# Causal mask of the first layer: set to zero by GpSimd behind the exponentials instead of added by TensorE ahead of them

## The chip, the cores and the metric

The kernel runs on one core of one Trainium2 chip. The metric is the device time of one launch, in microseconds; lower is better. A core has TensorE (PE, with PEld for its weight loads), VectorE (DVE), ScalarE (ACT), GpSimd (POOL) and SyncE (SP), each with an instruction stream of its own that runs in order; streams meet only at semaphores.

## What is computed

Two transformer layers with adaptive layer norm on `x` of 8 x 512 x 256 (8 batches of 512 tokens), each an attention and a mixture of experts. Only the attention of the first layer is touched: 16 heads of 16 in 4 groups that share keys and values, and causal.

```
scores = jnp.einsum('bhqd,bhkd->bhqk', q, k) * (1.0 / np.sqrt(d))
causal = jnp.triu(jnp.ones((s, s), dtype=bool), k=1)
scores = jnp.where(causal[None, None, :, :], -jnp.inf, scores)
attn = jax.nn.softmax(scores, axis=-1)
out = jnp.einsum('bhqk,bhkd->bhqd', attn, v)
```

Behind it come, per batch, the gated residual, a second layer norm, the router (6 of 64 experts), the shared expert, and a scatter of the token rows into slots of experts.

## The kernel before

`layer_zero` (L264) writes one stream per engine by hand. The work is cut into 32 **units** (batch, group of 4 heads) and each unit into 4 **chunks** of 128 keys; the queries of a chunk are the columns from the chunk's own block to the end, 512, 384, 256 or 128 of them (`cols`, L416). A batch has 16 chunks. Each chunk also carries two **ticks** (32 per batch) in which all engines do the side work of neighbouring batches: `side_work(p, t)` does, during the attention of batch p, the second half of batch p-1 (residual, norm, router), the routing, the scatter and the shared expert of batch p-2, and the projections of the batches p+1 and p+2.

For a chunk and each of its 4 heads j the steps are these.

- `max_scores` (L1110), for the unit two ahead: scores with queries on the partitions, plus a product of the identity with `mask_q` that adds -1e30 to the future part of the diagonal block. DVE takes the maximum over all keys (`reduce_max`, L785). The maxima of a unit are turned (`turn_max`), split into three bf16 rows (`split`, L792) and brought by three DMAs of SP (`max_rows`, L433) into `qs` as extra rows.
- `key_scores` (L1120): scores turned, keys on the partitions, with the maxima subtracted by those extra rows, plus a product of the identity with `mask_k` that adds -1e30 to the future part of the diagonal block. They go into one of three banks `st`.
- ACT writes `exp` of the bank to `pt[:, s % 2, j]` in SBUF (L749) and increments `exp_done`.
- `values` (L1133): when `exp_done` says that all four heads of the chunk are there, PE multiplies values and weights into `pv`; a column of ones in `vb` gives the sum of the weights. ACT evacuates `pv` once a unit (L668), just behind the exponentials of the next unit's first chunk, whose `values` wait for it.

PE's loop (from L1233) has a fixed order: a maximum product and a key product in turn, four times, the key products being heads 2 and 3 of this chunk and heads 0 and 1 of the next, side work in the middle and at the end, then `values` of this chunk.

POOL has no part in the attention before. Its stream (from L528) holds only side work: `root` (L546, the reciprocal root of the norms, ticks 15 and 20), the residual and the gates (L595, L602, L611, L616, ticks 8, 10, 20, 22), the splits of the projections (`rest` L582, ticks 29 to 31, and `parts` L587, ticks 1 to 3), `add_shared` (L567, tick 12), large DMAs that zero a table (L543, ticks 1, 4, 14, 19, 24, 29, 32 in all), and 24 indirect DMAs a batch that scatter token rows (L559, two a tick in ticks 11 to 22). SP stores the `parts` as stacks at tick 4 (L488 to L492), eleven DMAs, and its `max_rows` for the next unit follow them.

Of the kernel before, what the change touches and what calls it, by code (L numbers as in the profile page):

```python
# [53 lines left out]
def setup(nc, mem, A):  # L54
# [2 lines left out]
    mem.ident = sb("ident", [P, P], F32)  # L57
    mem.identb = sb("identb", [P, P], BF16)
    mem.mask_q = sb("mask_q", [P, P], BF16)
    mem.mask_k = sb("mask_k", [P, P], BF16)  # L60
    mem.before = sb("before", [P, P], BF16)
    mem.onesb = sb("onesb", [P, P], BF16)
    mem.modT = sb("modT", [P, 2, 6 * CC, B], F32)
# [20 lines left out]
    with ExitStack() as c:  # L84
# [38 lines left out]
        @block.gpsimd  # L123
        def _(pool):
            g = nc.gpsimd
            n = 0
            for t, v in ((mem.ident, 0.0), (mem.identb, 0.0), (mem.mask_q, 0.0), (mem.mask_k, 0.0),
                         (mem.before, 1.0), (mem.onesb, 1.0), (mem.memr, 0.0)):
                g.memset(t[:], v).then_inc(consts, 1)
                n += 1  # L130
            pool.wait_ge(consts, n)

            for t in (mem.ident, mem.identb):
                g.affine_select(out=t[:, :], in_=t[:, :], compare_op=ALU.not_equal, fill=1.0, base=0,
                                pattern=[[-1, P]], channel_multiplier=1).then_inc(consts, 1)

            g.affine_select(out=mem.mask_q[:, :], in_=mem.mask_q[:, :], compare_op=ALU.is_ge, fill=NEG, base=0,
                            pattern=[[-1, P]], channel_multiplier=1).then_inc(consts, 1)

            g.affine_select(out=mem.mask_k[:, :], in_=mem.mask_k[:, :], compare_op=ALU.is_ge, fill=NEG, base=0,  # L140
                            pattern=[[1, P]], channel_multiplier=-1).then_inc(consts, 1)

            g.affine_select(out=mem.before[:, :], in_=mem.before[:, :], compare_op=ALU.is_gt, fill=0.0, base=0,
                            pattern=[[1, P]], channel_multiplier=-1).then_inc(consts, 1)

        @block.scalar
        def _(s):

            s.wait_ge(small, 32)
            nc.scalar.activation(c_e[:, :, :], c_in[:, :, :], ACT.Exp, scale=-1.0).then_inc(act, 1)  # L150
            q = s.dma_start
            q(mem.wq0[:, :, :].rearrange("p c (h d) -> p c h d", d=16)[:, 0], A["L0_attn_Wq"].rearrange("h (c p) d -> c p h d", p=P)[0]).then_inc(loaded, 16)
            q(mem.wq0[:, :, :].rearrange("p c (h d) -> p c h d", d=16)[:, 1], A["L0_attn_Wq"].rearrange("h (c p) d -> c p h d", p=P)[1]).then_inc(loaded, 16)
            for w, n in ((mem.wk0, "k"), (mem.wv0, "v")):
                for cc in range(CC):
                    q(w[:, :, :].rearrange("p c (h d) -> p c h d", d=16)[:, cc], A[f"L0_attn_W{n}"].rearrange("h (c p) d -> c p h d", p=P)[cc]).then_inc(loaded, 16)
            with nc.allow_non_contiguous_dma(reason="small"):

                for g in range(4):
                    for j in range(4):  # L160
                        q(mem.bq0[64 * (g % 2) + j:64 * (g % 2) + j + 61:4, g // 2:g // 2 + 1],
                          A["L0_attn_bq"][4 * g + j, :].rearrange("(d o) -> d o", o=1)).then_inc(loaded, 16)
                q(mem.bk0[:, :], A["L0_attn_bk"].rearrange("h d -> (h d)").rearrange("(p o) -> p o", o=1)).then_inc(loaded, 16)
            q(mem.bv0[:, :], A["L0_attn_bv"].rearrange("h d -> (h d)").partition_broadcast(P)).then_inc(loaded, 16)
            q(mem.gbias[0][:, :], A["L0_ffn_gate_bias"].partition_broadcast(P)).then_inc(loaded, 16)
            q(mem.gbias[1][:, :], A["L1_ffn_e_bias"].partition_broadcast(P)).then_inc(loaded, 16)
            q(mem.wmem[:, 0:1], A["L1_attn_memory_weight"].partition_broadcast(P)).then_inc(memw, 16)
            s.wait_ge(consts, 7)
            for j in range(2):
                q(mem.memr[64 * j:64 * j + 64, j, 0:64], A["L1_attn_memory"]).then_inc(loaded, 16)  # L170
                q(mem.memr[64 * j:64 * j + 64, j, 64:65], A["L1_attn_memory_norm"]).then_inc(loaded, 16)

            s.wait_ge(memw, 16)
            nc.scalar.activation(mem.wmem[:, 1:2], mem.wmem[:, 0:1], ACT.Exp, scale=-1.0).then_inc(act, 1)
# [36 lines left out]

        @block.tensor
        def _(t):
            t.wait_ge(consts, 12)
            t.wait_ge(dve, 3)
            for l in range(2):
                for cc in range(CC):
# [46 lines left out]
def layer_zero(nc, mem):  # L264
# [20 lines left out]
    with ExitStack() as c:  # L285
# [3 lines left out]
        def sem(n):  # L289
            return mem.sem(f"l0_{n}")  # L290
# [4 lines left out]
        def carve(words):  # L295
# [88 lines left out]

        ld = [sem(f"ld{k}") for k in range(NBUF)]
        mrow = [sem(f"mrow{k}") for k in range(NBUF)]
        mx_done, items, st_done, exp_done, pv_done, m_turned, m_copied, m_split, evac, o_turned, quotients, finished = (
            sem(n) for n in ("mx", "items", "st", "exp", "pv", "mT", "mcopy", "msplit", "evac", "oT", "quot", "fin"))
        init, cleared, zeroed, wq_ok, vset, own, pown, up_ld = (
# [139 lines left out]
        def _(pool):  # L529
# [22 lines left out]
            def scatter(z, first, count):  # L552
# [5 lines left out]
                for n in range(first, first + count):  # L558
# [2 lines left out]
                                         in_=hb[:, z % 2, n // K, :], in_offset=None,  # L561
                                         bounds_check=SLOTS[0], oob_is_err=False).then_inc(sent[z % 2], 16)

            def add_shared(z):
                pool.wait_ge(g_gated, QB * z + QB)
                for i in range(QB):
                    last = TT(xb[:, z % 2, i], xb[:, z % 2, i], gated[:, i], ALU.add)  # L567
                last.then_inc(base_ok, 1)
# [74 lines left out]
            for p in range(B):  # L643
                for t in range(TICKS):
                    side_work(p, t)
            for t in (8, 10, 15):
                side_work(B, t)
            scatter(B - 2, 0, 12)
# [450 lines left out]
        def _(t_):  # L1099
# [20 lines left out]
            def key_scores(g, j):  # L1120
                if g == U * QB:
                    return
                u, s = g // QB, g % QB
                k, n = u % NBUF, g * 4 + j
                lo_, hi_ = cols(s)
                if s == 0 and j == 0:
                    wait(mrow[k], 48 * (u // NBUF + 1))
                if n >= 3:
                    wait(exp_done, n - 2)
                mm(st[:, n % 3, lo_:hi_], ks[k][0:KR, s * P:(s + 1) * P], qs[k][0:KR, j, lo_:hi_], start=True, stop=False)  # L1130
                mm(st[:, n % 3, lo_:lo_ + P], mem.identb[:, :], mem.mask_k[:, :], start=False, stop=True).then_inc(st_done, 1)  # L1131

            def values(u, s):  # L1133
                k = u % NBUF
                lo_, hi_ = cols(s)
                wait(exp_done, 4 * (u * QB + s) + 4)
                if s == 0 and u:
                    wait(evac, u)
                for j in range(4):
                    last = mm(pv[32 * j:32 * j + VW, lo_:hi_], vb[k][:, s, :], pt[:, s % 2, j, lo_:hi_], start=(s == 0), stop=(s == QB - 1))  # L1140
                last.then_inc(pv_done, 1)
# [1673 lines left out]
```

## Time and profile before

| | us |
|---|---|
| median of 3 runs | 2693.32 |
| lowest and highest | 2693.11, 2697.5 |
| the profiled execution | 2693.15 |
| its span, first to last instruction | 2691.4 |

The profile is of one execution. A row of a timeline gives start, duration, engine, line, operation, output and input, and how many instructions are merged; in brackets stand the idle time ahead of it and what ended it. Durations of PE overlap, since its matmuls are pipelined. The attention of layer 0 lies between about 119 us and 814 us of the span.

### The profile page before, as it was taken

To read this page: it belongs to the slowest core of one execution; us is meant where nothing else is said; L and a number is where in the kernel's file an instruction comes from. 1 tells how busy PE (TensorE), PEld (TensorE's weight loads), DVE (VectorE), ACT (ScalarE), POOL (GpSimd) and SP (SyncE) were. 2 spreads that over 40 slices of the span, in tenths; PEclk is the share of its full clock that TensorE was granted. 3 is DMA by queue.
4 is the path that set the end of the run, shared out by engine and by line. 5 is a ranking of instruction groups with operands and counts; after the bars stand their busy time and mean duration, and the time that the engine had idled before them with its cause. 6 is when DMAs were issued, how large, how long until landed. Compare 5 with 4: busy or idle time off the path is not lost. (4 is left out here: it accounts for less than half of the span.)

```text
span 2691.4 us, 41627 instructions
## 1 busy us (share of the span) xinstructions
PE 1997.2 (74%) x12156; PEld 974.9 (36%) x12157; DVE 1807.4 (67%) x4129; ACT 1287.8 (48%) x2820; POOL 1213.7 (45%) x1484
## 2 busy tenths in 40 slices
PE   4576887788776499993558788888878888876590
PEld 1233444444443388882212222222222222222360
DVE  3345767777768355554548888888978787875374
ACT  1254444445342166661136766666656657562130
POOL 1212556654656400003443546656574826145582
PEclk7788898999897799997569999898989889997795
DMA  3445554553227577774473222323232312223366
GB/s 107 135 144 171 176 182 157 170 164 113 81 82 233 151 218 218 218 217 138 108 269 86 74 75 85 92 65 87 61 85 62 86 33 61 60 83 104 72 98 202
DMA packets 337548, 338.00 MB, mean 126 GB/s; under 512 B 92652, under 2 KB 300643, under 8 KB 337370
## 3 DMA queue, kind: packets, MB, share of 16 engines
q1 hardware_dynamic: 282154, 223.58, 28.4%
q0 software_dynamic: 43264, 107.56, 13.7%
q10 hardware_dynamic: 11952, 4.71, 0.6%
q8 instruction: 84, 1.38, 0.2%
q14 instruction: 94, 0.77, 0.1%
HBM read 172.41 MB, written 178.31 MB: 130 GB/s over the span
## 5 line engine op out<-in xcount | busy, mean ns | idle before, releaser
L2035 DVE TENSOR_REDUCE negmax_l<-side_l 128x1 f32<-128x512 f32 x1024 | 673.7, 681 | 202.5 <-PE side_l L2377 199.7
L1999 ACT ACTIVATE we<-st_l 128x512 f32<-128x512 f32 x1024 | 552.2, 595 | 326.5 <-PE st_l L2389 321.4
L2377 PE MATMUL side_l<-we 48*128 48x512 bf16 x1024 | 362.2, 419 | 73.7 <-DVE negmax_l L2035 58.8
L2389 PE MATMUL st_l<-we 51*128 51x512 bf16 x1024 | 342.9, 415 | 93.5 <-DMA we<-mparts_l 84.6
L790 DVE TENSOR_REDUCE negmax_l<-side_l 128x1 f32<-128x384 f32 (+3 forms) x512 | 241.1, 483 | 193.0 <-PE side_l L1118 188.8
L749 ACT ACTIVATE wall<-st_l 128x256 f32<-128x256 f32 (+3 forms) x512 | 200.0, 435 | 248.4 <-PE st_l L1131 243.2
L2397 PE MATMUL pv_l<-we 128*32 128x512 f32 x2048 | 304.2, 668 | 12.7 <-ACT we L1872 11.0
L1117 PE MATMUL side_l<-wall 96*128 96x384 bf16 (+3 forms) x512 | 167.1, 329 | 83.8 <-DVE negmax_l L790 61.3
L559 POOL DMA_INDIRECT xs_d<-hb_l,gidx x192 | 195.7, 1019 | 72.7 <-issue 56.0
L1694 POOL DMA_INDIRECT we<-ys_d,gidx x192 | 190.0, 989 | 45.7 <-issue 41.6
L2377 PEld LDWEIGHTS side_l<-we 48*128 48x128 bf16 x1024 | 75.1, 96 | 361.0 <-DVE negmax_l L2035 234.0
L1130 PE MATMUL st_l<-wall 99*128 99x256 bf16 (+3 forms) x512 | 167.6, 330 | 47.1 <-DMA wall<-mparts_l 40.1
L1706 POOL TENSOR_TENSOR mrest_l<-mcopy_l,mparts_l 16x128 f32<-16x128 f32 x64 | 28.3, 443 | 384.1 <-ACT mcopy_l L1882 383.8
L1367 DVE COPY xT_e<-ps_x_e 128x512 f32<-128x512 f32 x128 | 82.6, 686 | 159.4 <-PE ps_x_e L1324 159.4
L1718 POOL DMA_INDIRECT xs_d<-hb_l,sidx_l x128 | 131.2, 1025 | 41.3 <-issue 37.8
L1829 POOL MEMSET half_l<- 128x4 f32 x1 | 0.1, 102 | 328.1 <-POOLq L2753 328.1
L1343 PE MATMUL ps_h_e<-xT_e,wr_e 128*128 128x128 f32 x1024 | 131.1, 282 | 12.7 <-ACT wr_e L1391 12.1
L1343 PEld LDWEIGHTS ps_h_e<-xT_e,wr_e 128*128 128x128 f32 x1024 | 120.8, 194 | 36.0 <-issue 35.5
L1391 ACT ACTIVATE wr_e<-wall 128x256 f32 x256 | 85.4, 404 | 89.8 <-issue 49.2
L1356 PE MATMUL ps_y_e<-wall,aT_e 128*128 x512 | 121.3, 380 | 0.3 <-ACT aT_e L1406 0.3
L1164 PE MATMUL misc_l<-wall 128*128 128x256 f32 (+1 forms) x320 | 101.2, 458 | 27.2 <-DVE mrest_l L801 14.0
L1118 PE MATMUL side_l<-mask_q,identb 128*128 128x128 bf16 x512 | 121.0, 237 | 0.0
(420 smaller groups left out, 4003.8 us busy)
## 6 DMA issues: line engine op xcount, KB each, us to landing
xs_d<-zrow_l POOLq DMA_DIRECT2D x32, 1024.0 KB
xin_e<-xs_d SPq DMA_DIRECT2D x64, 512.0 KB, 4.3
ys_d<-y_e SPq DMA_DIRECT2D x64, 512.0 KB, 3.2
wall<-q_stack SPq DMA_DIRECT2D x32, 384.0 KB
we<-q_stack SPq DMA_DIRECT2D x128, 96.0 KB
acc_d<-hb_l POOLq DMA_DIRECT2D x2, 4608.0 KB, 35.2
wall<-in_L_ffn_w_experts SPq DMA_DIRECT2D x8, 1024.0 KB, 9.6
wall<-in_L_ffn_w_experts SPq DMA_DIRECT2D x16, 512.0 KB, 7.3
```

What stands on the lines that cost most here:

```text
L559: g.indirect_dma_start(out=mem.xs_d[0:SLOTS[0] + 1, :], out_offset=bass.IndirectOffsetOnAxis(ap=mem.gidx[:, z * QB + n // K, n % K:n % K + ...
L749: act(pt[:, s % 2, j, lo_:hi_], st[:, (g * 4 + j) % 3, lo_:hi_], ACT.Exp, scale=scale).then_inc(exp_done, 1)
L790: V.tensor_reduce(negmax[:, u % 2, j, s:s + 1], side[:, n % 3, 0:(s + 1) * P], axis=AX.X, op=ALU.max, negate=True).then_inc(items, 1)
L1117: mm(side[:, n % 3, 0:w_], qs[k][0:RD, j, s * P:(s + 1) * P], ks[k][0:RD, 0:w_], start=True, stop=False)
L1130: mm(st[:, n % 3, lo_:hi_], ks[k][0:KR, s * P:(s + 1) * P], qs[k][0:KR, j, lo_:hi_], start=True, stop=False)
L1343: op = mm(ps_h[:, h, q, :], wr[:, k, 2 * h + q, cc * P:(cc + 1) * P], xT[:, 2 * h + q, cc * P:(cc + 1) * P], start=(cc == 0), stop=(cc == ...
L1694: g.indirect_dma_start(out=yk[:, r, :], out_offset=None, in_=mem.ys_d[0:SLOTS[0] + 1, :], in_offset=bass.IndirectOffsetOnAxis(ap=mem.gidx[ ...
L1999: act(pt[:, s % 2, ORDER[o], :], st[:, (g * 4 + o) % 3, :], ACT.Exp, scale=scale).then_inc(exp_done, 1)
L2035: V.tensor_reduce(negmax[:, u % 2, max_col(j), s:s + 1], side[:, n % 3, :], axis=AX.X, op=ALU.max, negate=True).then_inc(items, 1)
L2377: mm(side[:, n % 3, :], qs[k][r:r + RD, h, s * P:(s + 1) * P], ks[k][r:r + RD, :], start=True, stop=True).then_inc(mx_done, 1)
L2389: mm(st[:, n % 3, :], ks[k][r:r + KR, s * P:(s + 1) * P], qs[k][r:r + KR, h, :], start=True, stop=True).then_inc(st_done, 1)
L2397: last = mm(pv[32 * j:32 * j + VW, :], vb[k][:, s, :], pt[:, s % 2, j, :], start=(s == 0), stop=(s == QB - 1))
```

## The change

The tile `mask_k` and its product on PE go away, so a bank `st` now keeps plain shifted scores in the future part. POOL gets `mask_future`: for each chunk, when all four exponentials are written, it sets the future part of the diagonal block of the four heads to zero in `pt`, with four selects of 128 x 128. It is called in POOL's stream behind the side work of each even tick. `values` waits for it with a new semaphore, `masked`. The setup loses a memset and a select, and two counts waited for there are lower.

```
-            g.affine_select(out=mem.mask_k[:, :], in_=mem.mask_k[:, :], compare_op=ALU.is_ge, fill=NEG, base=0,
-                            pattern=[[1, P]], channel_multiplier=-1).then_inc(consts, 1)
...
-            s.wait_ge(consts, 7)
+            s.wait_ge(consts, 6)
...
-            t.wait_ge(consts, 12)
+            t.wait_ge(consts, 10)
...
+            def mask_future(n):
+
+                s = n % QB
+                lo_, _ = cols(s)
+                pool.wait_ge(exp_done, 4 * n + 4)
+                for j in range(4):
+                    last = g.affine_select(out=pt[:, s % 2, j, lo_:lo_ + P], in_=pt[:, s % 2, j, lo_:lo_ + P], compare_op=ALU.is_ge, fill=0.0,
+                                            base=0, pattern=[[1, P]], channel_multiplier=-1)
+                last.then_inc(masked, 1)
...
             for p in range(B):
                 for t in range(TICKS):
                     side_work(p, t)
+                    if t % 2 == 0:
+                        mask_future(p * G * QB + t // 2)
...
-                mm(st[:, n % 3, lo_:hi_], ks[k][0:KR, s * P:(s + 1) * P], qs[k][0:KR, j, lo_:hi_], start=True, stop=False)
-                mm(st[:, n % 3, lo_:lo_ + P], mem.identb[:, :], mem.mask_k[:, :], start=False, stop=True).then_inc(st_done, 1)
+                mm(st[:, n % 3, lo_:hi_], ks[k][0:KR, s * P:(s + 1) * P], qs[k][0:KR, j, lo_:hi_], start=True, stop=True).then_inc(st_done, 1)
...
                 wait(exp_done, 4 * (u * QB + s) + 4)
+                wait(masked, u * QB + s + 1)
```

## Rows read from the trace of the kernel before

**Rows 1.** The page's part 1: busy time of each engine, share, instructions

```profile
PE 1997.2 (74%) x12156; PEld 974.9 (36%) x12157; DVE 1807.4 (67%) x4129; ACT 1287.8 (48%) x2820; POOL 1213.7 (45%) x1484
```

**Rows 2.** Timeline of PE: `values`, the first two chunks and the last

```profile
121.55 1.06 PE L1140 MATMUL pv_l<-wall 128*32 128x512 f32 x8
124.22 0.85 PE L1140 MATMUL pv_l<-wall 128*32 128x384 f32 x8
...
812.98 0.42 PE L1140 MATMUL pv_l<-wall 128*32 128x128 f32 x8 [0.42 <-ACT wall L749]
```

**Rows 3.** Stretches: length, busy time of each engine, clock, DMA share, GB/s

```profile
381.00:468.00 87.00, 68.76 (x463) 37.99 (x463) 64.26 (x177) 37.96 (x87) 53.56 (x59) 0.88 0.50 162
```

**Rows 4.** Timeline of PE: `values` of c0, c11, c12, and the next c0

```profile
373.33 1.06 PE L1140 MATMUL pv_l<-wall 128*32 128x512 f32 x8 [0.29 <-ACT wall L668]
...
437.28 0.42 PE L1140 MATMUL pv_l<-wall 128*32 128x128 f32 x8
...
445.66 1.66 PE L1140 MATMUL pv_l<-wall 128*32 128x512 f32 x8
...
469.15 1.06 PE L1140 MATMUL pv_l<-wall 128*32 128x512 f32 x8 [0.34 <-ACT wall L668]
```

**Rows 5.** Timeline of POOL in the same batch

```profile
373.79 2.27 POOL L587 TENSOR_TENSOR wall<-wall 128x512 bf16<-128x512 f32 x2 [5.64 <-ACT wall L722]
...
398.32 1.05 POOL L559 DMA_INDIRECT xs_d<-hb_l,gidx  x1 [3.34 <-DVE gidx L945]
...
407.20 4.32 POOL L567 TENSOR_TENSOR xb_l<-xb_l,gated_l 128x256 f32<-128x256 f32 x4 [3.95 <-DVE gated_l L1002]
...
416.96 0.94 POOL L543 DMA_DIRECT2D xs_d<-zrow_l  x1
...
421.89 1.05 POOL L548 TENSOR_TENSOR rstd_l<-mv_l,half_l 128x4 f32<-128x4 f32 x1 [1.42 <-DVE mv_l L827]
...
423.31 0.24 POOL L550 TENSOR_SCALAR nmr_l<-nmr_l 128x4 f32<-128x4 f32 x1
...
430.55 0.97 POOL L559 DMA_INDIRECT xs_d<-hb_l,gidx  x1 [0.30 <-issue]
...
439.29 3.12 POOL L611 TENSOR_TENSOR hb_l<-xn_c_l,gates_l 128x256 f32<-128x256 f32 x4
...
447.77 3.17 POOL L616 TENSOR_TENSOR hb_l<-hb_l,gates_l 128x256 f32<-128x256 f32 x4
```

**Rows 6.** Timeline of ACT: last exponentials of c5, L673, exponentials of c12

```profile
403.04 0.88 ACT L749 ACTIVATE wall<-st_l 128x384 f32<-128x384 f32 x2 [2.84 <-PE st_l L1131]
...
439.40 2.08 ACT L673 ACTIVATE wall<-wall,nmr_l,rstd_l 128x256 f32<-128x256 f32 x4 [2.85 <-POOL nmr_l L550]
441.38 2.02 ACT L749 ACTIVATE wall<-st_l 128x512 f32<-128x512 f32 x4
```

**Rows 7.** Timeline of PE: the first key product of c4

```profile
393.08 0.39 PE L1130 MATMUL st_l<-wall 99*128 99x512 bf16 x1 [2.43 <-DMA wall<-mparts_l]
393.31 0.22 PE L1131 MATMUL st_l<-mask_k,identb 128*128 128x128 bf16 x1
393.37 0.38 PE L1117 MATMUL side_l<-wall 96*128 96x512 bf16 x1
```

**Rows 8.** Timeline of POOL in the setup

```profile
2.87 0.29 POOL L140 TENSOR_SCALAR_AFFINE_SELECT mask_k<-mask_k 128x128 bf16<-128x128 bf16 x1
3.11 0.29 POOL L143 TENSOR_SCALAR_AFFINE_SELECT before<-before 128x128 bf16<-128x128 bf16 x1
```

**Rows 9.** The line L567: durations in ns, minimum, median, maximum

```profile
L567 POOL TENSOR_TENSOR xb_l<-xb_l,gated_l x24: 719/1137/1437, 310.4 to 778.0; 128x256 f32<-128x256 f32 x24
```

**Rows 10.** Timeline of SP's DMA issues in the same batch

```profile
376.13 7.80 SPq L488 DMA_DIRECT2D q_stack<-wall  x6
...
388.49 3.44 SPq L437 DMA_DIRECT2D wall<-mparts_l  x3
```

**Rows 11.** Timeline of POOL behind the attention

```profile
820.61 2.78 POOL L595 TENSOR_TENSOR wall<-wall,gates_l 128x256 f32<-128x256 f32 x4 [4.63 <-DMA gates_l<-mod_d]
```

More of the change, by code:

```diff
@@ L59, in setup @@
     mem.mask_q = sb("mask_q", [P, P], BF16)
-    mem.mask_k = sb("mask_k", [P, P], BF16)
     mem.before = sb("before", [P, P], BF16)
@@ L126, in _ @@
             n = 0
-            for t, v in ((mem.ident, 0.0), (mem.identb, 0.0), (mem.mask_q, 0.0), (mem.mask_k, 0.0),
+            for t, v in ((mem.ident, 0.0), (mem.identb, 0.0), (mem.mask_q, 0.0),
                          (mem.before, 1.0), (mem.onesb, 1.0), (mem.memr, 0.0)):
@@ L386, in layer_zero @@
         mrow = [sem(f"mrow{k}") for k in range(NBUF)]
+        masked = sem("masked")
         mx_done, items, st_done, exp_done, pv_done, m_turned, m_copied, m_split, evac, o_turned, quotients, finished = (
```

## The prediction

> **What bounds the kernel now.** I read the page's first part, then the busy times by stretch, then the timelines of PE, ACT, POOL and SP over one batch of the first layer. The page shows no engine full: PE 74% and POOL 45% of the span [rows 1]. The change touches only the attention loop of layer 0, where the timelines find `values` (L1140) from 121.55 us to 813 us [rows 2, 4]. In steady batches, 87 us hold PE 68.8 us, DVE 64.3 us, ACT 38.0 us and POOL 53.6 us [rows 3]: POOL is busier than its 45%. One batch takes 469.15 - 373.33 = 95.8 us [rows 4].
>
> I call the 16 chunks of a batch (4 units of 4 key blocks) c0 to c15; in chunk s the exponentials, the mask and `values` follow each other, and a batch has ticks 0 to 31, two to a chunk. What POOL does there is read in order. Until tick 10 it waits for others. From tick 11 on come 24 indirect scatters, 1.28 us apart (0.97 us and 0.30 us of issue), beside other steps: the first at 398.32 us, the last of tick 22 (`hb_l` L616) done at 450.94 us [rows 5]. PE's `values` of c11, the chunk of that tick, begins at 437.28 us [rows 4]. So POOL already trails by 14 us at c11. Today nobody but ACT's L673 notices, and it waits 2.85 us [rows 6]. POOL catches up by c14. What bounds c11's `values` now is PE and ACT themselves.
>
> **What is removed.** 512 `mask_k` products on PE. One starts 0.06 us before the next product [rows 7], at full clock. At 1.2 GHz instead of 2.4 GHz it would be 0.12 us, so 31 to 61 us of PE time in all. Where PE waits for DVE, for a DMA or (new) for POOL it gives nothing: c3 to c11 of most batches. I take 0.22 us a chunk for about 5 chunks of a steady batch, 1 us; and nearly 1.5 us in each of the first two batches. The setup loses one memset and one select, about 0.5 us of POOL ahead of a long wait: nothing. The shorter wait counts (6, 10) follow from that: nothing.
>
> **What is added.** 512 selects of 128x128. The nearest rows are those of the setup: 0.29 us, started 0.24 us apart [rows 8]. Four of them last 3 x 0.25 + 0.29 = 1.04 us. Ends: four at 0.24 us pipelined without a gap, 1.0 us, and four stretched as `xb_l` L567 is between its minimum of 719 ns and its median of 1137 ns [rows 9], so 1.6 us. I take 1.04 us, since one operand is read instead of two. A handoff between engines is 0.1 us (POOL's `parts` ends at 376.06 us, SP issues at 376.13 us [rows 5, 10]). So `values` can start 1.2 us after the last exponential instead of 0.1 us.
>
> The Trainium skill (GPSIMD Engine Reference, Specifications) says that GpSimd shares its SBUF interfaces with VectorE and contends with DVE instructions of two SBUF inputs. The L567 row agrees in kind. By that rule the selects would take the upper end and the sum would be 2851 us; as a mechanism of this kernel it is the second rival.
>
> **What the wait queues.** POOL is in order. The mask of chunk s stands behind everything of tick 2s and before, and holds back everything after it: scatters, `root`, the gates, `rest` and `parts`, the zeroing DMAs. PE's `values` holds back the products of the next chunk, of which two key products have already run; so ACT is at most two exponentials ahead, DVE at most three maxima.
>
> Place one, **c1**. `parts` (L587, three of 1.15 us for the next batch) now runs ahead of PE and ends at 376.06 us [rows 5]. `values` of c0 starts at 373.33 us, behind a 0.6 us evacuation that follows c0's exponentials [rows 4]; these end near 372.7 us. In the new order mask c0 ends near 373.85 us (the evacuation hides half of it), then L587 1.15, a zeroing DMA 0.9, L587 1.15, mask c1 1.04 (to 378.1 us), L587 1.15: 379.25 us, 3.2 us later. SP begins the eleven stores of the stacks at the moment it ends (376.13 us), and the three rows of maxima for the next unit are queued behind them (388.49 us) [rows 10]. PE already waits for these at c4, 2.43 us [rows 7]. So the whole loop is 3.2 us late at c4, in place of what the masks of c0 to c3 cost.
>
> Place two, **c5 to c11**, the main term. From the end of c5's exponentials (403.04 + 0.88 = 403.92 us [rows 6]) to mask c11, POOL now has, without a pause:
> - seven masks, 7 x 1.05 = 7.35 us (c5 to c11)
> - 24 scatters x 1.28 = 30.7 us
> - `add_shared` (L567) 4.32 us
> - two `root`, 421.89 to 423.55 us = 1.66 each, 3.3 us
> - the two `hb` steps, 3.12 + 3.17 = 6.3 us
> - two zeroing DMAs, 0.94 each, 1.9 us
> - handoffs 0.2 us
>
> [rows 5, 8]. Sum 54.1 us. Today this stretch takes 437.28 - 403.92 = 33.4 us [rows 4, 6]. So c11's `values` comes 20.7 us later, with place one 23.9 us. The steps grow by place: mask c6 is only some 1 us late (DVE sets the pace there), c8 about 6, c9 8, c10 15 and c11 21 us beyond place one.
>
> Given back behind c11: between c11 and c12 now lie 8.4 us [rows 4], which hold ACT's wait for POOL and then four exponentials. Both will be half over when PE is released. I take 4.9 us instead, as for a chunk with two turns of rows: -3.5 us. From c12 to c15 PE turns rows or projects in the second half of a chunk; `values` starts over 2 us after the last exponential (c12: 445.66 against 441.38 + 2.02 = 443.40 us [rows 4, 6]), so the mask is covered. If that cover were gone it would cost 1.1 us a chunk. With 1 us of spared products a steady batch is 23.9 - 3.5 - 1 = +19.4 us.
>
> The sum by batch:
> - batches 2, 3 and 4, with the scatters of two batches back: 3 x 19.4 = 58 us
> - batch 5, where the zeroing DMAs have run out: 17.5 us
> - batch 6, without the zeroing and without the second `root` (chain 50.5 us), c4's DMA wait nearly gone, less to give back: 16 us
> - batch 7: chain 50.5 us against the same stretch there, 32.4 us now (+18); behind it chunks c12 to c15 take about 2 us each today and nothing covers their masks, +3.5 us. But the tail gives back: after the last `values` (812.98 us) POOL's next work started only at 820.61 us, held by a gate load behind its own lag and by DVE [rows 2, 11]; when POOL has paced the loop both are done, -4.5 us. 17 us
> - batch 0: no scatters; place one gives 3.7 us, five of the uncovered chunks (period 124.22 - 121.55 = 2.67 us, all PE [rows 2]) 1 us each, less 1.5 us: 7 us
> - batch 1: likewise, with the `hb` steps ahead of c11: 7.5 us
>
> Together +123 us. Everything behind the loop (experts, layer 1) starts that much later and is otherwise the same. The profiled run has 2693.15 us (span 2691.4 us), the median of the runs is 2693.32 us, so no correction: 2693.2 + 123 = 2816 us.
>
> **Rivals.**
> 1. *Only the handoff counts.* If PE's stalls are taken back behind c11 almost whole (DVE's and ACT's head start) and the late stores are absorbed, what is left is 1 us on the uncovered chunks, some 50 of 128, minus 15 us spared: +35 us, 2728 us. For it: DVE is 74% busy in a batch [rows 3], so PE is not the only pacer. Against: DVE can be only three maxima ahead, and the chain of 54.1 us is longer than 33.4 us whatever DVE does.
> 2. *Selects under contention.* 1.6 us for four, 0.5 us more on each of some nine masks per batch in the six late batches (27 us), and on 12 uncovered ones before (8 us): 2816 + 35 = 2851 us. For it is the L567 row; against it are the `hb` steps, also of two operands and 128x256, at 0.78 us each (3.12 / 4) where L567's take 1.08 us (4.32 / 4): the stretch depends on the moment [rows 5, 9].
> 3. *Faster.* The masks are hidden and PE's 512 products fall away on the path: -31 us at most at full clock, 2662 us. That needs POOL's chain between c5 and c11 to be at most 33.4 us. With masks and other steps at 23.4 us, a scatter would have to issue in 0.42 us instead of 1.28 us. The rows have 0.97 us and the issue [rows 5].
> 4. *The change does not order as it says*: POOL's masks pass the scatters or `values` doesn't wait. The diff puts the mask into the one POOL stream after the tick's side work, and `values` waits for `masked`; then the time would be near 2690 us, within what can be told.
>
> **How the numbers follow.** The forecast, POOL's queue paces c5 to c11 with uncontended selects: 0.70, 2790 to 2840 us. Rival 2: 0.14. Rival 1: 0.10. Rival 3: 0.03. Rival 4: 0.03. The range runs from 2766 us (part of rival 1: 8 us more regained in each late batch) to 2878 us (rival 2, and half clock on PE behind its longer stalls, some 4 us a batch). About 0.2% or 5 us is what a measurement of this kernel can tell from no change. Faster by more: 0.03 (rival 3); within: 0.03 (rival 4); slower: 0.94.
>
> **What would show it.** In the changed profile: selects at 0.25 to 0.3 us, x512 in four to a chunk; PE's idle time ahead of L1140 released by POOL, small at c5 to c7 and 3 to 7 us at c8, c10 and c11; POOL without idle from c5 to c11 for about 54 us; a batch of about 115 us for batches 2 to 4; the DMA wait at c4 near 5.5 us instead of 2.43 us. Step two is wrong if c11's `values` isn't 20 us later against c5's exponentials, step one if the stores still start 6 us after c0's. The forecast fails low if the stretch c12 to c4 shrinks by more than 4 us a batch, high if four selects take over 1.3 us.

## The result, and the profile after

| | before | after |
|---|---|---|
| median of the runs, us | 2693.8 (4 runs) | 2807.77 (4 runs, 2794.35 to 2810.28) |
| the profiled execution | 2693.15 | 2806.82 |
| its span | 2691.4 | 2805.1 |
| granted clock, mean of the span | 0.866 | 0.841 |

The ratio after to before is 1.0409 [1.0378, 1.0441]: slower by 114 us. The forecast was 2816 us, so the total is 8 us off; whether its terms were right is another matter, and several were not.

From the page of the changed kernel, parts 1 and 5 (columns of part 5: line, engine, operation, output and input, count; busy time and mean ns of one; idle time just before, and what ended it):

```profile
PE 2019.5 (72%) x11644; PEld 969.3 (35%) x11645; DVE 1820.1 (65%) x4129; ACT 1289.2 (46%) x2820; POOL 1341.9 (48%) x1994
...
L567 POOL TENSOR_SCALAR_AFFINE_SELECT wall<-wall 128x128 f32<-128x128 f32 x512 | 136.0, 303 | 293.8 <-ACT wall L758 293.7
...
L1149 PE MATMUL pv_l<-wall 128*32 128x512 f32 (+3 forms) x1024 | 120.2, 548 | 135.0 <-POOL wall L567 130.5
```

PE has 512 matmuls fewer than before, yet its busy share fell only from 74% to 72%, and its busy time rose from 1997.2 us to 2019.5 us [rows 1]. `values`, now L1149, waits 130.5 us for the selects (L567). So POOL does release PE. (The new lines shift those behind them: `values` is L1149 instead of L1140, `key_scores` L1139 instead of L1130, `add_shared` L574 instead of L567, which is now the select.) The same row also says that POOL sat idle 293.7 us before its selects, waiting for ACT: POOL is the late one only in some places of a batch. The timeline says which. `values` of batch 3 on PE, from c0 to the next batch's c0 (the rows of c2 to c7, c9 and c13 to c15 are left out):

```profile
395.38 1.07 PE L1149 MATMUL pv_l<-wall 128*32 128x512 f32 x8 [0.98 <-POOL wall L567]
401.35 3.78 PE L1173 MATMUL misc_l<-hT_c_l,wall 128*128 128x512 f32 x4 [3.46 <-DVE mrest_l L810]
405.06 1.51 PE L1149 MATMUL pv_l<-wall 128*32 128x384 f32 x8
...
455.42 1.94 PE L1149 MATMUL pv_l<-wall 128*32 128x512 f32 x8 [4.88 <-POOL wall L567]
...
472.99 1.08 PE L1149 MATMUL pv_l<-wall 128*32 128x256 f32 x8 [4.73 <-POOL wall L567]
482.24 0.65 PE L1149 MATMUL pv_l<-wall 128*32 128x128 f32 x8 [3.93 <-POOL wall L567]
486.72 1.07 PE L1149 MATMUL pv_l<-wall 128*32 128x512 f32 x8
...
508.04 1.07 PE L1149 MATMUL pv_l<-wall 128*32 128x512 f32 x8 [0.98 <-POOL wall L567]
```

They answer to [rows 4]. The batch takes 508.04 - 395.38 = 112.7 us instead of 95.8 us. The waits for POOL stand at c8, c10 and c11 and behind c11 there is none at c12, as forecast; those at c6, c7 and c9 are 0.7 to 1.9 us. The wait of 3.46 us ahead of c1 was not forecast.

The other side of the same stretch, POOL and the end of c5's exponentials on ACT (first row):

```profile
427.31 0.87 ACT L758 ACTIVATE wall<-st_l 128x384 f32<-128x384 f32 x2 [2.83 <-PE st_l L1139]
```

```profile
428.26 1.04 POOL L567 TENSOR_SCALAR_AFFINE_SELECT wall<-wall 128x128 f32<-128x128 f32 x4 [2.13 <-ACT wall L758]
...
435.07 4.29 POOL L574 TENSOR_TENSOR xb_l<-xb_l,gated_l 128x256 f32<-128x256 f32 x4
439.32 1.01 POOL L567 TENSOR_SCALAR_AFFINE_SELECT wall<-wall 128x128 f32<-128x128 f32 x4
...
469.11 2.75 POOL L618 TENSOR_TENSOR hb_l<-xn_c_l,gates_l 128x256 f32<-128x256 f32 x4
471.83 1.01 POOL L567 TENSOR_SCALAR_AFFINE_SELECT wall<-wall 128x128 f32<-128x128 f32 x4
...
477.95 2.99 POOL L623 TENSOR_TENSOR hb_l<-hb_l,gates_l 128x256 f32<-128x256 f32 x4
480.91 1.19 POOL L567 TENSOR_SCALAR_AFFINE_SELECT wall<-wall 128x128 f32<-128x128 f32 x4
```

From 427.31 + 0.87 = 428.18 us to `values` of c11 at 482.24 us are 54.1 us, against 33.4 us before and 54.1 us in the forecast's list. The select ahead of c10 ends at 472.84 us and that of c11 at 482.10 us; `values` follows within 0.15 us each time. Each mask stands behind a gate step that it has nothing to do with.

By batch, from c0's `values` to the next batch's (batch 7: to the last `values`):

| batch | 0 | 1 | 2 | 3 | 4 | 5 | 6 | 7 |
|---|---|---|---|---|---|---|---|---|
| before, us | 75.6 | 80.3 | 95.8 | 95.8 | 94.7 | 93.9 | 86.0 | 69.3 |
| after, us | 75.1 | 83.9 | 112.8 | 112.7 | 115.6 | 113.0 | 101.5 | 97.0 |
| more | -0.6 | +3.6 | +16.9 | +16.8 | +20.9 | +19.2 | +15.5 | +27.7 |
| forecast | +7 | +7.5 | +19.4 | +19.4 | +19.4 | +17.5 | +16 | +21.5 |

(The differences are of unrounded times. The forecast's +17 for batch 7 is +21.5 in the loop and -4.5 behind it.) The batches add up to 120.0 us. The first `values` is 2.1 us later, 123.69 us against 121.55 us [rows 2], so the last one is 122.1 us later; the tail gives 8.4 us back, which leaves the 113.7 us of the two profiled executions.

### The profile page after: what moved, and what is told of

It is laid out like the page before. It is cut to its first block and busy times, and to the rows that moved or that the text cites. A ratio compares the mean times of both kernels' runs of the same rounds, so it can differ in the third digit from the quotient of the medians.

```text
span 2805.1 us, 41209 instructions
## 1 busy us (share of the span) xinstructions
PE 2019.5 (72%) x11644; PEld 969.3 (35%) x11645; DVE 1820.1 (65%) x4129; ACT 1289.2 (46%) x2820; POOL 1341.9 (48%) x1994
## 5 line engine op out<-in xcount | busy, mean ns | idle before, releaser
L2386 PE MATMUL side_l<-we 48*128 48x512 bf16 x1024 | 362.1, 420 | 75.6 <-DVE negmax_l L2044 60.8
L567 POOL TENSOR_SCALAR_AFFINE_SELECT wall<-wall 128x128 f32<-128x128 f32 x512 | 136.0, 303 | 293.8 <-ACT wall L758 293.7
L1126 PE MATMUL side_l<-wall 96*128 96x384 bf16 (+3 forms) x512 | 178.2, 355 | 62.4 <-DVE negmax_l L799 41.3
L1149 PE MATMUL pv_l<-wall 128*32 128x512 f32 (+3 forms) x1024 | 120.2, 548 | 135.0 <-POOL wall L567 130.5
L1139 PE MATMUL st_l<-wall 99*128 99x256 bf16 (+3 forms) x512 | 180.8, 363 | 23.9 <-DMA wall<-mparts_l 21.1
L1127 PE MATMUL side_l<-mask_q,identb 128*128 128x128 bf16 x512 | 128.1, 251 | 0.0
```

The source lines that it names most:

```text
L1126: mm(side[:, n % 3, 0:w_], qs[k][0:RD, j, s * P:(s + 1) * P], ks[k][0:RD, 0:w_], start=True, stop=False)
L2386: mm(side[:, n % 3, :], qs[k][r:r + RD, h, s * P:(s + 1) * P], ks[k][r:r + RD, :], start=True, stop=True).then_inc(mx_done, 1)
```

## The experiments

To compare kernels by place, I use one table: the mean time over batches 2, 3 and 4 from the `values` of one chunk to that of the next, taken from PE's timeline. The column c8 is the time from c7's `values` to c8's, and "c5 to c11" the time from c5's `values` to c11's, so the sum of the six periods c6 to c11.

| kernel | c1 | c3 | c1+c3 | c8 | c9 | c10 | c11 | c5 to c11 | c12 |
|---|---|---|---|---|---|---|---|---|---|
| before | 5.56 | 9.81 | 15.4 | 3.15 | 3.71 | 5.11 | 3.05 | 30.3 | 8.58 |
| after | 9.69 | 8.41 | 18.1 | 8.27 | 6.20 | 11.38 | 9.25 | 51.1 | 4.63 |
| e1, products back | 5.83 | 12.83 | 18.7 | 8.26 | 6.15 | 11.38 | 9.25 | 50.9 | 5.02 |
| e3, one short memset | 5.49 | 13.59 | 19.1 | 6.51 | 5.29 | 10.32 | 8.13 | 45.3 | 4.73 |
| e4, scatters spread | 9.72 | 8.41 | 18.1 | 5.02 | 5.38 | 8.77 | 6.39 | 42.0 | 6.14 |
| e5, masks ahead | 5.20 | 13.83 | 19.0 | 8.11 | 6.30 | 7.43 | 10.16 | 47.6 | 6.64 |
| e6, DVE's step later | 4.86 | 13.83 | 18.7 | 8.27 | 6.19 | 11.38 | 9.27 | 52.3 | 4.93 |
| e7, before, zeroing later | 5.55 | 8.41 | 14.0 | 3.37 | 3.70 | 5.11 | 3.05 | 30.5 | 7.95 |

The key products for heads 0 and 1 of c4 stand ahead of c3's `values`, so a wait for the three rows of maxima shows up in column c3.

**The products alone.** Experiment 1 is the changed kernel with `mask_k` and its 512 products put back; the selects stay.

```
+                mm(st[:, n % 3, lo_:hi_], ks[k][0:KR, s * P:(s + 1) * P], qs[k][0:KR, j, lo_:hi_], start=True, stop=False)
+                mm(st[:, n % 3, lo_:lo_ + P], mem.identb[:, :], mem.mask_k[:, :], start=False, stop=True).then_inc(st_done, 1)
```

> The changed kernel with the 512 mask_k products put back on PE, so that both masks are there. If POOL's queue paces the loop (theory), the products are hidden wherever PE waits for POOL or DVE and cost about 1 us in a batch with scatters and 1.5 us in the first two: 2816 us against 2807.8 us for the changed kernel. If PE still paces the loop (rival), all 512 products show, 31 to 61 us: 2839 to 2869 us.

Measured: 2805.4 us (2798.55 to 2813.07), 1.0409 [1.0378, 1.044] to before, the same ratio as the changed kernel. Leaving the products out gained nothing that can be told.

**Neither products nor selects.** Experiment 2 is the changed kernel without the selects and the wait.

```
-                    if t % 2 == 0:
-                        mask_future(p * G * QB + t // 2)
...
-                wait(masked, u * QB + s + 1)
```

> The changed kernel without the selects and without PE's wait for them: future keys of the diagonal blocks are left in the weights. This is the price of the products alone. Theory: about 9 to 12 us below the kernel before, 2682 us, since most of the products lie beside waits for DVE and DMA. Rival (the products are on the path everywhere): 31 us or more below, 2662 us or less.

Measured: 2696.39 us, 1.0015 [0.9997, 1.0034]. I had expected 2682 us, and this is not faster than before. The timeline of PE in experiment 2, at c4 of a batch:

```profile
390.73 0.61 PE L1137 MATMUL st_l<-wall 99*128 99x512 bf16 x1 [2.98 <-DMA wall<-mparts_l]
```

The wait for the rows of maxima was 2.43 us before [rows 7] and is 2.98 us now, and the period of the table's column c3 has a mean of 11.28 us against 9.81 us. The wait is not the larger part of this. From that key product to the `values` of c3, in the same batch, the kernel before takes 2.72 us and experiment 2 takes 4.91 us, although it has two products fewer there. The rows show the stretch (start and end, length; busy time of PE, PEld, DVE, ACT and POOL with counts; granted clock, 1.00 for 2.4 GHz and 0.50 for 1.2 GHz; DMA share; GB/s), the kernel before first:

```profile
393.08:395.80 2.72, 2.71 (x15) 1.87 (x15) 0.83 (x2) 1.09 (x2) 1.90 (x3) 1.00 0.00 0
390.73:395.64 4.91, 4.91 (x12) 3.08 (x12) 0.82 (x2) 1.19 (x2) 1.34 (x2) 0.50 0.02 3
```

So PE ran at half clock there. It is not this place alone: from the first `values` to the last the mean granted clock is 0.90 before and 0.86 in experiment 2, and with some 500 products fewer PE is busy for the same 537 us.

```profile
121.55:812.98 691.43, 537.41 (x3867) 291.37 (x3867) 472.84 (x1344) 319.82 (x734) 344.97 (x384) 0.90 0.46 146
122.47:821.98 699.51, 537.07 (x3361) 271.91 (x3361) 474.26 (x1343) 319.80 (x734) 344.34 (x384) 0.86 0.46 145
```

This left open what the products would be worth once the wait at c4 is gone; experiments 7 and 8 take it up.

**The handoff without the selects.** Experiment 3 keeps order and wait, but the four selects of a chunk are one memset of one column.

```
-                for j in range(4):
-                    last = g.affine_select(out=pt[:, s % 2, j, lo_:lo_ + P], in_=pt[:, s % 2, j, lo_:lo_ + P], compare_op=ALU.is_ge, fill=0.0,
-                                            base=0, pattern=[[1, P]], channel_multiplier=-1)
-                last.then_inc(masked, 1)
+                g.memset(note[:, :], 0.0).then_inc(masked, 1)
```

> The changed kernel with the four selects of a chunk replaced by one memset of a single column (0.1 us): POOL still waits for the exponentials and PE still waits for POOL, but the future keys are left in the weights. It splits the order from the work. Theory: the queue remains, the chain from c5 to c11 gets 7 x 0.95 = 6.6 us shorter in each of six batches (40 us), about 18 uncovered chunks of the first two batches 0.95 us each (15 us), c1 1 us each (6 us): 2748 us. Rival (the selects' own time is the loss): 2690 us.

Measured: 2759.06 us, 1.0244 [1.021, 1.0278]. With POOL doing next to nothing for the attention (the memset lasts 98 ns), 65 us of the 114 us are still there: they are the price of the place in the queue. The selects' own time is the other 49 us. In the table, c5 to c11 takes 45.3 us, 5.8 us under the changed kernel's; six masks of 1.04 us are 6.2 us. Column c1 is as before and column c3 is 13.59 us: with c1 undisturbed, the late stores of the stacks show up at c4, as the forecast's place one said.

**The queue thinned out.** Experiment 4 spreads the 24 scatters over ticks 11 to 31 instead of two a tick in 11 to 22.

```
+    SHARE = [0] * 11 + [1] * 13 + [2, 1, 2, 1, 2, 1, 1, 1]
...
-                if live(z) and p < B and 11 <= t < 11 + QB * K // 2:
-                    scatter(z, 2 * (t - 11), 2)
+                if live(z) and p < B and SHARE[t]:
+                    scatter(z, sum(SHARE[:t]), SHARE[t])
```

> The changed kernel with the 24 scatters of a batch issued over ticks 11 to 31, one a tick in ticks 11 to 23 and 11 in the last 8, instead of two a tick in ticks 11 to 22. Nothing else is touched. Theory: up to tick 22 twelve scatters fewer stand ahead of mask c11, 12 x 1.28 = 15.4 us in each of six batches, and c12 to c15 have POOL time free: 2808 - 85 = 2723 us. Rival (what counts is the length of the handoff, not what stands in the queue): 2805 us or more.

Measured: 2758.97 us, 1.0237 [1.0207, 1.0267]. The direction is right: moving half of the scatters past c11 takes 49 us off. It is less than the 85 us I expected. Twelve scatters of 1.28 us left the stretch, 15.4 us, but c5 to c11 shrank by 9.1 us only. POOL's timeline of experiment 4:

```profile
432.10 2.53 POOL L568 TENSOR_SCALAR_AFFINE_SELECT wall<-wall 128x128 f32<-128x128 f32 x4
...
443.80 1.01 POOL L568 TENSOR_SCALAR_AFFINE_SELECT wall<-wall 128x128 f32<-128x128 f32 x4 [5.39 <-ACT wall L759]
```

At c7 POOL waits 5.39 us for the exponentials: with a shorter queue ahead of it POOL is no longer the pacer at c6 and c7, so those microseconds are not to be had. And at c6 four selects took 2.53 us where they take 1.01 us elsewhere, beside DVE's steps (see the last section). Batch 7 gained less as well: its scatters now lie beside c12 to c15, whose periods are 4.96, 4.79, 4.74 and 4.01 us.

**The mask ahead of its tick.** Experiment 5 calls `mask_future` ahead of the side work of the even tick instead of behind it.

```
-                    side_work(p, t)
                     if t % 2 == 0:
                         mask_future(p * G * QB + t // 2)
+                    side_work(p, t)
```

> The changed kernel with the mask of a chunk ahead of the side work of its even tick in POOL's stream instead of behind it. Theory (what counts is how much POOL work lies between two masks): mask c11 passes the 5.6 us of tick 22 (two scatters, the second gates step), but now L602 of tick 10 (2.8 us) stands between c5 and c6, and the 5.6 us stand ahead of mask c12, whose chunk then takes some 2 us more than the 4.6 us it has: 1 us less a batch, 2803 us. Rival (each mask waits only for what its own tick puts ahead of it): 7 us at tick 20 and 5.6 us at tick 22 in six batches, 2735 us.

Measured: 2802.14 us, 1.039 [1.0373, 1.0408]: no better than 6 us, as my theory had it. Passing one tick's side work helps c10 (7.43 us instead of 11.38 us), and c11 (10.16 us) and c12 (6.64 us) take 3 us of it back, since a mask still follows everything of all earlier ticks and POOL waits for the exponentials with that work behind it.

**DVE's step at c1.** In the changed kernel PE waits 3.46 us for DVE at c1. The timelines of POOL and DVE there:

```profile
394.25 1.02 POOL L567 TENSOR_SCALAR_AFFINE_SELECT wall<-wall 128x128 f32<-128x128 f32 x4 [3.42 <-ACT wall L758]
...
397.17 1.19 POOL L594 TENSOR_TENSOR wall<-wall 128x512 bf16<-128x512 f32 x1
398.27 1.04 POOL L567 TENSOR_SCALAR_AFFINE_SELECT wall<-wall 128x128 f32<-128x128 f32 x4
399.27 1.16 POOL L594 TENSOR_TENSOR wall<-wall 64x512 bf16<-64x512 f32 x1
```

```profile
397.60 2.92 DVE L913 TENSOR_SCALAR pages_i_l<-ranks_l 128x128 int32<-128x128 f32 x1
```

DVE's step began while POOL was at work and ended at 400.52 us, 0.09 us behind the end of POOL's run at 400.43 us: the rest of one split, four selects and another split. In the kernel before, the same step does the same on a shorter run:

```profile
375.56 0.59 DVE L904 TENSOR_SCALAR pages_i_l<-ranks_l 128x128 int32<-128x128 f32 x1
```

It ends at 376.15 us, 0.09 us behind `parts`, 376.06 us [rows 5]. Experiment 6 puts DVE's step one tick later, away from that run.

```
-                        if t >= 2:
+                        if t >= 3:
                             next(placing, None)
```

> The changed kernel with DVE's placing of the tokens begun one tick later (tick 3 instead of 2). In the changed kernel DVE's first step of it (128x128 in SBUF, 0.23 us when POOL rests) lasts 2.92 us and ends 0.1 us behind POOL's run of two splits and four selects; PE waits 3.46 us for DVE there. Theory (DVE is held by POOL's run, and the stores' delay of 3.2 us is hidden behind it): the step falls behind POOL's run and takes 0.23 to 0.3 us, c1's period falls from 9.7 to 5.6 us, and the DMA wait at c4 comes back, c3's period rises from 8.4 to 12.6 us; the time stays, 2803 to 2810 us. Rival (the held step is the loss of place one, the DMA isn't): 4 us in four batches, 2790 us.

Measured: 2808.91 us, 1.0426 [1.0398, 1.0453]. The step itself is cured and the time is not. DVE and PE in experiment 6:

```profile
404.30 0.23 DVE L913 TENSOR_SCALAR pages_i_l<-ranks_l 128x128 int32<-128x128 f32 x1
```

```profile
419.63 0.61 PE L1139 MATMUL st_l<-wall 99*128 99x512 bf16 x1 [3.95 <-DMA wall<-mparts_l]
```

2.92 us became 0.23 us and c1 fell to 4.86 us, but the wait for the maxima came back at c4, 3.95 us, and c1+c3 is 18.7 us against 18.1 us. Two waits lie one behind the other; each covers the other, and only their sum counts, 3 to 4 us over before.

**The wait at c4 itself.** Experiment 7 is the kernel *before* with one constant changed: the ticks at which POOL issues the DMAs that zero a table.

```
-    ZP, ZTICKS = 8, (1, 4, 14, 19, 24, 29)
+    ZP, ZTICKS = 8, (21, 22, 24, 26, 28, 29)
```

> The kernel before, with its six zeroing DMAs of a batch issued in ticks 21, 22, 24, 26, 28 and 29 instead of 1, 4, 14, 19, 24 and 29; nothing of the mask is touched. In the kernel before PE waits 16.4 us and 13.3 us at c4 of the first two batches, and 1.3 to 2.4 us in the next four, for maxima queued behind the stores of the stacks, while zeroing DMAs of 1 MB run. Theory (the zeroing delays the stores): 6 us less in batch 0 as in the changed kernel, 3 us in batch 1, 1.4 us in each of four: 2694 - 14 = 2680 us. Rival (the stores are late by their own issue and bytes): 2694 us.

Measured: 2681.36 us beside 2694.95 us of before, 0.9943 [0.9928, 0.9958]: faster than both kernels, as expected. Where it comes from can be read in the first batch. SP's queue in the kernel before, in the changed kernel and in experiment 7, in this order:

```profile
124.45 6.33 SPq L488 DMA_DIRECT2D q_stack<-wall  x6
...
137.80 6.16 SPq L437 DMA_DIRECT2D wall<-mparts_l  x3
```

```profile
130.07 5.78 SPq L485 DMA_DIRECT2D q_stack<-wall  x6
...
140.32 2.30 SPq L434 DMA_DIRECT2D wall<-mparts_l  x3
```

```profile
126.14 4.19 SPq L488 DMA_DIRECT2D q_stack<-wall  x6
...
133.68 2.31 SPq L437 DMA_DIRECT2D wall<-mparts_l  x3
```

and the waits of PE for these rows, in the same order:

```profile
145.11 0.61 PE L1130 MATMUL st_l<-wall 99*128 99x512 bf16 x1 [16.42 <-DMA wall<-mparts_l]
...
217.97 0.61 PE L1130 MATMUL st_l<-wall 99*128 99x512 bf16 x1 [13.25 <-DMA wall<-mparts_l]
```

```profile
143.78 0.61 PE L1139 MATMUL st_l<-wall 99*128 99x512 bf16 x1 [9.81 <-DMA wall<-mparts_l]
```

```profile
137.12 0.61 PE L1130 MATMUL st_l<-wall 99*128 99x512 bf16 x1 [7.02 <-DMA wall<-mparts_l]
...
208.30 0.61 PE L1130 MATMUL st_l<-wall 99*128 99x512 bf16 x1 [7.64 <-DMA wall<-mparts_l]
```

Before, nothing holds POOL back in batch 0, and it issues three zeroing DMAs of 1 MB in a row at 124.32 us, together with SP's stores:

```profile
124.32 2.61 POOL L543 DMA_DIRECT2D xs_d<-zrow_l  x3
```

SP's issue of the three small DMAs behind the stores then takes 6.16 us instead of 2.3 us. In the changed kernel the masks hold POOL back as well: the zeroing DMAs are issued one at a time,

```profile
124.61 0.90 POOL L540 DMA_DIRECT2D xs_d<-zrow_l  x1
...
129.95 0.86 POOL L540 DMA_DIRECT2D xs_d<-zrow_l  x1
```

and the wait is 9.81 us. In experiment 7 they are out of the way and the wait at c4 of batches 2 to 4 is gone too: column c3 is 8.41 us. The loop as a whole is 20.5 us shorter, 670.9 us against 691.4 us; of this the profiled execution keeps 8.4 us, as it starts the loop 1.7 us later and takes 10.3 us more behind the last `values` (1888.8 us against 1878.5 us). Why it does is not shown.

**Products again, with the wait at c4 gone.** Experiment 8 is experiment 2 with the zeroing at the ticks of experiment 7.

```
-    ZP, ZTICKS = 8, (1, 4, 14, 19, 24, 29)
+    ZP, ZTICKS = 8, (21, 22, 24, 26, 28, 29)
...
-                        mask_future(p * G * QB + t // 2)
...
-                wait(masked, u * QB + s + 1)
```

> The same move of the zeroing DMAs in the kernel without mask_k products, selects and wait (future keys of the diagonal blocks left in the weights). Without the move the products were worth nothing (1.0015, interval 0.9997 to 1.0034), and the DMA wait at c4 was longer by what had been saved ahead of it. Theory (that wait took the gain): with the stores earlier the products are worth 5 to 10 us, so 2672 us against 2680 us for the same move with the products. Rival (the products lie beside DVE's work everywhere): both the same within 3 us.

Measured: 2678.35 us, 0.9929 [0.9908, 0.9949]; experiment 7, which has all the products, is at 0.9943 [0.9928, 0.9958]. I had expected 2672 us against 2680 us. The loop from the first `values` to the last is 670.9 us in experiment 7 and 670.0 us in experiment 8. So without that wait, too, leaving the products out gains nothing that can be told. But they are not hidden everywhere. In batch 3, from c3's `values` to c8's, experiment 8 is 0.62 us shorter (29.65 us against 30.27 us), and it loses 0.97 us in the next chunk, where PE is busy throughout at a lower clock (experiment 7 first):

```profile
411.18:414.88 3.70, 3.30 (x29) 1.76 (x29) 2.58 (x12) 3.32 (x8) 2.79 (x4) 1.00 0.57 198
414.20:418.87 4.67, 4.67 (x25) 2.18 (x25) 2.83 (x13) 3.54 (x8) 3.70 (x4) 0.59 0.61 218
```

Over the whole loop the same holds as in experiment 2: the mean granted clock is 0.87 without the products and 0.90 with them.

```profile
123.26:794.16 670.90, 535.75 (x3868) 293.23 (x3868) 473.88 (x1344) 319.33 (x734) 346.44 (x385) 0.90 0.48 151
125.49:795.46 669.97, 526.86 (x3361) 266.52 (x3361) 470.62 (x1344) 318.67 (x734) 346.13 (x385) 0.87 0.48 151
```

The other runs agree. Averaged over the span, the clock with the products and without them is 0.861 to 0.867 and 0.853 to 0.860 (experiments 7 and 8), 0.845 to 0.851 and 0.838 to 0.841 (experiment 1 and the changed kernel), and 0.859 to 0.868 and 0.850 to 0.860 (before and experiment 2). Why the clock is lower without the products is not shown.

**Everything that helped, together.** Experiment 9 is the changed kernel with the edits of experiments 4, 5 and 7.

```
+    ZP, ZTICKS = 8, (21, 22, 24, 26, 28, 29)
+    SHARE = [0] * 11 + [1] * 13 + [2, 1, 2, 1, 2, 1, 1, 1]
...
+                if live(z) and p < B and SHARE[t]:
+                    scatter(z, sum(SHARE[:t]), SHARE[t])
...
                     if t % 2 == 0:
                         mask_future(p * G * QB + t // 2)
+                    side_work(p, t)
```

> The changed kernel with the three moves together: scatters over ticks 11 to 31, masks ahead of their tick's side work, zeroing DMAs in ticks 21 to 29. It asks how near the selects come to the kernel before when POOL's stream is rearranged for them. Theory: the spread gave 49 us and the place in the tick 5 us; the zeroing gives 14 us as without selects: 2808 - 68 = 2740 us, still slower than before, because a mask behind a chunk's last exponential is a serial step of 1.2 us that nothing covers in some 60 of 128 chunks. Rival (the queue was the whole loss): at or below 2700 us.

Measured: 2746.96 us, 1.0188 [1.0161, 1.0215]. With all that I found, the selects on POOL still cost 1.9%, some 50 us, over before, and by the two ratios (1.0188 and 0.9943) some 66 us over experiment 7. Of its loop, 745.1 us against 670.9 us, c5 to c11 has 36.5 us against 30.5 us in each of batches 2 to 4.

## Why the prediction was right or wrong

- **Place two, POOL's queue from c5 to c11: right.** The forecast's list came to 54.1 us and the trace has 54.1 us; +20.7 us in batch 3, +20.8 us in the mean of batches 2 to 4. Experiments 3 and 4 show that it is the queue: next to no work in place of the selects leaves more than half of the loss, and moving scatters away takes 49 us off. By place I had c8 6, c9 8, c10 15, c11 21 us; summing the table's differences from c6 on gives c8 5.8, c9 8.3, c10 14.6, c11 20.8 us. The give-back behind c11 was right too: 4.48 us against a forecast of 4.9 us.
- **The selects' duration: right.** Four mostly take 1.01 to 1.04 us, the median of one is 292 ns. The second rival's 1.6 us for four did not come, except beside single steps (the longest of the 512 has 578 ns, and one stretch of experiment 4 has 2.53 us for four). In that rival's sum, 12 chunks at 0.5 us are 6 us and not 8 us.
- **Place one: size right, mechanism hidden by another.** The forecast: `parts` ends 3.2 us later, the stores start later, the wait at c4 grows from 2.43 us to 5.5 us. The trace shows c1 to c4 +2.7 us together, but as a wait for DVE at c1 and none at c4. The forecast's test for this step ("the DMA wait at c4 near 5.5 us") failed. What I missed is a step of DVE that did not end here until POOL's run had ended. I had both rows before me in the kernel before, 0.59 us for a step that is 0.23 us elsewhere, ending with `parts`, and did not ask what a longer run would do. Experiments 1, 3, 5 and 6, where DVE's step misses most or all of that run, show the forecast mechanism with its wait at c4, 3.3 to 3.7 us for c1+c3.
- **The products: wrong.** The forecast had 1 us a steady batch and 1.5 us in each of the first two. Experiments 1, 2 and 8 found nothing that can be told from zero. The forecast let the products count in about 5 chunks of a steady batch, and some chunks do get shorter (experiment 8, c3 to c8). What it put at nothing is what the change does to PE's clock: without the products the mean granted clock of the loop is 0.86 or 0.87 instead of 0.90, and a chunk at half clock can lose more than was gained (0.97 us against 0.62 us in batch 3 of experiment 8). A longer wait takes a part as well (0.55 us at c4 in experiment 2). How the loss divides between clock and waits over the whole loop is not measured.
- **Batches 0 and 1: wrong.** Forecast +7 and +7.5 us, measured -0.6 and +3.6 us with 2.1 us more ahead of the first `values`. The masks did cost on the uncovered chunks; in the forecast that was five times 1 us, and the rows have c5 at 3.75 us instead of 2.67 us and c10 at 3.47 us instead of 2.37 us. But the wait for the maxima fell from 16.42 us to 9.81 us. Counted from the first `values`, PE reached this wait 3.1 us later, so that it covered that much of what the masks cost, and the rows came 3.5 us sooner (20.09 us against 23.56 us), with POOL no longer running ahead with its zeroing DMAs. The forecast looked at what is queued behind the new wait on POOL, and took every delay there as a loss. Experiment 7 shows that these DMAs are better late.
- **Batch 7: term too small.** Behind c11 I had +3.5 us for four chunks. The periods are 3.66, 4.51, 3.77 and 3.96 us against 2.56, 2.35, 1.88 and 1.87 us, +7.2 us. The mask makes PE wait for exponentials and selects one after the other (1.17 to 1.61 us of waiting for POOL in PE's rows), and PE's steps are slower as well, 0.66 us for c15's `values` against 0.42 us [rows 2]: over these four chunks the granted clock is 0.50 after and 1.00 before. The rest of the miss in this batch's loop is 1.7 us from c5 to c11 (+19.7 us against +18 us) and 1.1 us at c1. The tail behind the last `values` gave back 4.1 us at POOL's next work (938.68 - 935.11 = 3.57 us against 7.63 us [rows 2, 11]); I had 4.5 us, and another 4 us came off by the end that I did not trace to a cause.
- **The sum** came within 8 us since these errors partly cancel, which is luck: batches 2 to 6 together +89.3 us against a forecast of 91.7 us, batches 0 and 1 11.5 us less than forecast, batch 7's loop 6.2 us more, the start 2.1 us more and the end 3.9 us less. One thing lies across these terms: the mean granted clock of the loop is 0.80 after against 0.90 before, and PE is busy for 560 us instead of 537 us although it has some 500 products fewer. The forecast had half clock behind the longer stalls only in its upper bound. How many of the 114 us go with the clock is not separated; from c5 to c11 of batches 2 to 4 POOL's queue, with steps as long as forecast, accounts for the whole 20.8 us. The row of the loop after, to be set beside that of before under experiment 2:

```profile
123.69:935.11 811.42, 560.47 (x3362) 283.24 (x3363) 496.84 (x1366) 321.09 (x732) 476.16 (x898) 0.80 0.39 126
```

## What to carry to other kernels

Work that an engine does on the critical path costs what is queued ahead of it in that engine's stream, not its own duration: list that queue step by step, from the event that releases the work to its end, and set it against the same stretch before. Removing an operation need not pay, even from the busiest engine: here 512 products were worth nothing, also once the nearest wait had been taken away, and the granted clock was lower without them. So compare the clock of both kernels before you explain a gain that did not come. And when a change holds an engine back, look at what that engine used to issue early: DMAs that come later can help (14 us here, 2694.95 to 2681.36 us on one chip, by moving them on purpose and leaving the mask alone).

## What the runs showed of the hardware that I had not expected

- A short step of DVE from SBUF to SBUF can be held while POOL works. L913, 128x128, lasts 0.23 us alone, 0.59 us beside the rest of one instruction of POOL, and 2.92 us beside the rest of one split, four selects and another split, back to back, each time ending 0.09 us behind them. In experiment 4 a cast of 16x128 on DVE does the same beside POOL's L575, which ends at 432.15 us:

```profile
429.55 2.71 DVE L814 CAST mparts_l<-mrest_l 16x128 bf16<-16x128 f32 x1
```

  It ends at 432.26 us, and the same cast lasts 0.20 us where it is not held. Reductions of DVE from PSUM beside POOL keep their 0.42 us (128x256). But POOL need not pause for such a step to end. In the changed kernel L956 on DVE takes 0.52 us instead of 0.19 us and ends at 424.13 us, in the midst of four instructions of POOL that run until 426.12 us:

```profile
423.61 0.52 DVE L956 TENSOR_SCALAR more_l<-new_l 128x64 f32<-128x64 f32 x1
```

```profile
423.35 2.77 POOL L609 TENSOR_TENSOR xb_l<-xb_l,wall 128x256 f32<-128x256 f32 x4
```

  What decides whether a step of DVE gets through between two instructions of POOL or waits for several, the runs don't show. The Trainium skill (Advanced Engine Details and Errata, VectorE Performance Modes) says that VectorE's second SBUF port is shared with GpSimd, so that GpSimd and VectorE's two-port instructions, which need source and destination in SBUF, block each other. The rows above agree that such steps are blocked: L913 takes 2.69 us more than alone.
- It goes the other way too: right behind that cast, DVE runs two steps with two SBUF operands (L977 and L980, 0.96 us each), and POOL's four selects took 2.53 us instead of 1.01 us.
- The pause of PE at c1 cost more than its own length. PE was granted 2.4 GHz from 373.3 to 378.9 us of the kernel before. In the changed kernel, behind the wait of 3.46 us at c1, the granted clock is 0.50 (1.2 GHz) from 401.4 to 405.0 us, and four products last 3.78 us instead of 1.98 us. The windows of the changed kernel (start and end, length, busy time of PE, PEld, DVE, ACT and POOL with counts, granted clock, DMA share, GB/s):

```profile
395.40:401.30 5.90, 2.49 (x21) 1.16 (x21) 4.28 (x7) 2.27 (x6) 5.84 (x9) 0.91 0.64 219
401.40:405.00 3.60, 3.60 (x4) 1.13 (x4) 2.01 (x10) 0.00 (x0) 0.00 (x0) 0.50 1.04 409
```
- SP's issue of three small DMAs behind its stores takes 6.16 us when POOL issued three DMAs of 1 MB as the stores began, and 2.3 us when it did not (experiment 7, batch 0).
